# Turned values laid out by group: the moving columns of an attention gather side by side in SBUF

### Which function is being tuned?

```python
k_idx = jnp.argsort(keys, axis=-1)
k_sorted = jnp.take_along_axis(keys, k_idx, axis=-1)
v_sorted = jnp.take_along_axis(v, k_idx[..., None], axis=2)
top_vals = v_sorted[:, :, -k:, :]          # k = 32
bot_vals = v_sorted[:, :, :k, :]
attn_top = jax.nn.softmax(q[..., None] * top_keys[:, :, None, :], axis=-1)
out_top = jnp.einsum('bhsk,bhkd->bhsd', attn_top, top_vals)
...
x = x + 0.5 * ffn0(layernorm(x))
x = x + attn(layernorm(x))
x = x + 0.5 * ffn0(layernorm(x))
x = x + 0.5 * ffn1(layernorm(x))
x = x + scan(layernorm(x))
x = x + 0.5 * ffn1(layernorm(x))
```

### What does the change do?

VectorE's turn writes each group's 32 columns (two value halves `c`, sixteen high parts `a`) next to each other, with the group `g` as the outermost dimension, where before the group was the innermost. VB is f32, so a step from one group to the next is 128 bytes now and was 4; the copies and subtractions that make V3 go over the whole block in either order, and V3 has the same layout in bf16. The gather's moving operand is a run of 32 adjacent bf16 elements, where it was 32 elements with a step of 64 bytes. The stationary operand, the number of instructions and the order of the schedule are the same.

```diff
@@ turn_values (VectorE)
-                vb = VB.rearrange("p (c a g) -> p c a g", c=2, a=16)
+                vb = VB.rearrange("p (g c a) -> p c a g", c=2, a=16)
                 for c in range(2):
                     copied(dve, f"v{c}", b)
                     ins = nc.vector.transpose(vb[:, c, :, :], V[b][s][c].rearrange("p (a b) -> p a b", b=32))
@@ gather (TensorE)
-                v3 = [v.rearrange("p (c a g) -> p c a g", c=2, a=16) for v in V3]
+                v3 = [v.rearrange("p (g ca) -> p g ca", g=G32) for v in V3]
                 ohb = OHB.rearrange("p (k j g) -> p g (k j)", g=G32, k=4)
...
                         ins = nc.tensor.matmul(dst[:, g * 32:(g + 1) * 32], ohb[:, gg],
-                                               v3[k][:, :, :, gg], start=(k == 0), stop=(k == 2))
+                                               v3[k][:, gg, :], start=(k == 0), stop=(k == 2))
```

### What did one profiled run look like?

The page is one execution under the profiler, slowest core; times in us unless marked ns, Lnnn a source line. Parts: engine busy times, 40 slices in busy tenths (PEclk is TensorE's granted clock), DMA queues, the critical chain, the costliest instruction groups (busy, mean ns, idle before and its releaser), DMA issues.

```text
span 628.0 us, 7000 instructions
## 1 busy us (share of the span) xinstructions
PE 560.2 (89%) x2476; PEld 359.7 (57%) x2476; DVE 392.1 (62%) x715; ACT 211.6 (34%) x365; POOL 188.0 (30%) x177
## 2 busy tenths in 40 slices
PE   0789899969999988999999999978866997999997
PEld 0334347526574544867788866744323644578886
DVE  7978995897894483345561385365897667553220
ACT  0332120666556457212461255401224511221220
POOL 1100004033126223307532064437360754710000
PEclk9999999977885689999999999998998998999999
DMA  8600100000000000000200000000000000000000
GB/s 325 215 0 1 50 1 1 1 18 18 1 18 18 1 1 2 0 2 0 89 0 1 2 1 1 0 0 1 1 0 1 1 2 0 1 1 1 33 2 33
DMA packets 7106, 13.18 MB, mean 21 GB/s; under 512 B 2032, under 2 KB 5152, under 8 KB 6560
## 3 DMA queue, kind: packets, MB, share of 16 engines
q1 hardware_dynamic: 4480, 7.43, 3.6%
q10 hardware_dynamic: 2592, 5.30, 2.3%
HBM read 10.64 MB, written 1.05 MB: 19 GB/s over the span
## 4 chain that ended last, share of the span: by engine, by line
PE 71%; DVE 16%; ACT 6%; issue 4%; POOL 2%; DMA 0%; DVEq 0%; SPq 0%; POOLq 0%; ACTq 0%
PE bank L1560 21%; PE bank L1649 19%; PE bank L1766 5%; PE bank L1574 4%; PE bank L1595 4%; PE bank L1707 2%; DVE U L1116 2%; PE bank L1725 2%; PE bank L1607 2%; PE bank L1516 2%; DVE U L1123 2%; DVE U L1446 1%; PE bank L1505 1%; PE bank L1666 1%; DVE XH L1156 1%
## 5 line engine op out<-in xcount | busy, mean ns | idle before, releaser
L780 POOL TENSOR_TENSOR U<-HT,U 128x512 f32<-128x512 f32 x54 | 59.5, 1124 | 76.1 <-DVE HT L1466 34.0
L1766 PE MATMUL bank<-U 128*128 128x512 f32 x96 | 49.9, 626 | 14.1 <-DVE bank L1379 6.3
L1649 PE MATMUL bank<-WDN,HT 128*128 128x256 f32 x256 | 56.6, 379 | 0.0
L1560 PE MATMUL bank<-XTH,WUGH 128*128 128x512 f32 x128 | 55.5, 434 | 0.0
L1311 DVE SCALAR_TENSOR_TENSOR HT<-bank,WSUG,SG 128x512 f32<-128x512 f32 x32 | 23.9, 751 | 48.4 <-PE bank L1560 39.7
L1649 PEld LDWEIGHTS bank<-WDN,HT 128*128 128x128 f32 x256 | 48.5, 190 | 7.9 <-issue 1.4
L1379 DVE TENSOR_TENSOR bank<-bank,U 128x512 f32<-128x512 f32 x54 | 37.6, 698 | 24.4 <-PE bank L1766 20.8
L1560 PE MATMUL bank<-XTL,WUGH 128*128 128x512 f32 x128 | 50.4, 394 | 0.0
L1560 PE MATMUL bank<-XTH,WUGL 128*128 128x512 f32 x128 | 50.3, 393 | 0.0
L794 POOL TENSOR_TENSOR RSTD<-VEPS,NHALF 128x4 f32<-128x4 f32 x12 | 14.0, 1166 | 111.5 <-DVE VEPS L1145 111.5
L1560 PE MATMUL bank<-XT,WGHOST 128*128 128x512 f32 (+1 forms) x96 | 43.0, 596 | 4.7 <-DVE WGHOST L1128 2.1
(11 more groups left out here) (210 smaller groups left out, 1106.8 us busy)
## 6 DMA issues: line engine op xcount, KB each, us to landing
U<-in_w_ug ACTq DMA_DIRECT2D x2, 1024.0 KB, 11.2
U<-in_w_in SPq DMA_DIRECT2D x1, 1344.0 KB, 5.6
U<-in_gu_idx SPq DMA_DIRECT2D x1, 1120.0 KB, 8.8
X<-in_x SPq DMA_DIRECT2D x2, 512.0 KB, 10.5
WDN<-in_w_dn ACTq DMA_DIRECT2D x2, 512.0 KB, 13.9
U<-HT SPq DMA_DIRECT2D x16, 64.0 KB, 2.0
CST<-in_cst ACTq DMA_DIRECT2D x1, 892.0 KB, 11.2
U<-in_down_idx SPq DMA_DIRECT2D x1, 640.0 KB, 19.5
```

The source lines that it names most:

```text
L780: nc.gpsimd.tensor_tensor(W[n % WBUFS].rearrange("p (h c) -> p h c", c=HP), xd, ft.unsqueeze(2).to_broadcast([P, NH, HP]), ALU.mult).then_ ...
L1560: ins = nc.tensor.matmul(dst[0:rows, :], w, xt, start=(t == 0), stop=(t == len(terms) - 1))
L1649: ins = nc.tensor.matmul(dst[:, i * D:(i + 1) * D], lhs(2 * j + i), rhs, start=(m == 0 and i == 0), stop=(m == last and i == 1), skip_grou ...
L1766: done(nc.tensor.matmul(dst[:, :], GM4[:, t, lv, :], W[n % WBUFS] if lv else XDT[b][:, t, :], start=(t == 0 and lv == LEVELS - 1), stop=Tr ...
```

### What were the times without the change?

| | |
|---|---|
| time, median of 3 runs | 633.53 us (630.69 to 635.12) |
| the profiled execution | 629.77 us, its span 628.0 us |
| mean granted TensorE clock | 0.945 of full speed |
| PE (matmul) busy | 560.2 us, 89% |
| PEld (weight load, overlaps PE) busy | 359.7 us, 57% |
| DVE (VectorE) busy | 392.1 us, 62% |
| ACT (ScalarE) busy | 211.6 us, 34% |
| POOL (GpSimd) busy | 188.0 us, 30% |
| chain that ended last, by engine | PE 71%, DVE 16%, ACT 6%, issue 4%, POOL 2% |
| chain, the gather's matmuls (L1574) | 4% of the span |

### What was predicted before the run?

The prediction took TensorE to set the pace in the attention gathers, 142 to 208 us, by spread column reads or instruction issue. From 633.5 us, less 2.5 for the gathers, plus 0.5 for slower transposes, it forecast 631.5 us, range 625 to 636.5.

### Did it help?

About level: a run takes 0.42% less time than it did.

| | before | changed |
|---|---|---|
| time, median of 8 runs each | 632.77 us (630.45 to 635.12) | 630.15 us (627.41 to 631.77) |
| ratio, 95% interval | | 0.9958 (0.9937 to 0.9978) |
| the profiled execution, its span | 629.77 us, 628.0 us | 629.92 us, 628.1 us |
| the gathers' matmuls, busy | 27.1 us | 24.7 us |
| a transpose of VectorE, mean | 691 ns | 1051 ns |

A forecast was written before the change was run, and what follows sets the result against it.

The forecast's parts named there:

- That the gathers lie on the path, and don't go by the clock: Attention gathers, 142 to 208 us: TensorE sets the pace, some 25 us of matmuls on the chain, clock not setting it.
- The size of the saving, 2.5 us: Gather matmuls on TensorE: adjacent moving columns save at most a fifth, 5.2 us; half of that taken, 2.5 us.
- The halving for issue: Gather matmuls: issue of 768 short instructions may set the pace and packing save nothing, so 2.5 of 5.2 us taken.
- That the slower turns cost little: VectorE's eight transposes: spread writes add 0.9 us per turn of 1024 elements, 3.6 us for four, 0.5 on the path.
- The room that was named: Around the gathers: VectorE idle 11.9 us before picking values, ScalarE waiting 11.2 us, so slower turns mostly fit.
- The slower end, 639 us: Transposes double, 5.5 us in all, delaying picking in every group, gathers gain nothing; slower by over 1% had chance 0.1.
- That a gain over 1% is unlikely: Gather matmuls: over 1% needs more than 16 ns saved per matmul, above the fifth; chance 0.2.

### Why was the prediction right, and which of its steps were not?

**Main cause.** The gain comes from TensorE reading the 32 moving columns of each gather matmul side by side. A pair of weight load and matmul, from the start of one matmul to the next, took 68.0 ns before and 61.9 after: 6.1 ns on 384 pairs, or 2.3 us. The medians differ by 2.6 us (632.77 to 630.15 us). With this half of the change alone the kernel took 629.39 us, ratio to before 0.9951 (0.9934 to 0.9967), at 62.4 ns a pair; with VectorE's half alone 633.02 us, ratio 1.0013 (0.9993 to 1.0034), at 69.7 ns a pair. Each figure a pair is from one profiled execution; those of the two halves, which read in the same two ways, differ by 7.3 ns, or 2.8 us. About 0.7 us of the 2.6 may be a higher granted clock (0.945 in the mean, 0.941 in the recorded executions of the kernel before), an estimate from how the time of the kernel before went with its clock.

**That the gathers lie on the path, and don't go by the clock: right, but for a wait that was left out.** The prediction said that what a matmul saves there mostly comes off the end. In the profiled executions it did so only in part: TensorE was busy 2.4 us less from the first gather to the last, and that stretch got 0.7 us shorter. The fourth set's gather waits until its values are split, which begins only when the third gather ends; the splitting ended at 197.05 us before and at 197.01 after, and TensorE, done earlier than before, stood idle for 1.57 us. The prediction had no term for this, and no run takes this wait away. That the pace doesn't go by the clock holds: half a gather took 3.50 us at a granted clock of 1.00 and of 0.50 before, 3.15 and 3.10 after. This left spread reads or the issue of instructions as what sets the pace, and the runs decide for the reads: with the weights adjacent as well the same instructions went at 25.9 ns a pair, 25.3 where the granted clock was 1.00. The Trainium skill, on the page TensorE: Matmul & The Clock Gate, section Back-to-back issue gap, has an issue floor of about 25 ns from one matmul to the next, for up to 64 columns without their weight loads; the 25.3 ns measured here, with a load to each, agree.

**The size of the saving, 2.5 us: right in size by luck, as the step behind it doesn't hold.** The prediction took every streamed column at one price, the moving ones as 32 of 160, at most a fifth of the gathers or 5.2 us, and halved that because issue might set the pace. There is no such share, and issue doesn't set the pace. The four combinations, in ns a pair, from one profiled execution each:

| | weights 64 bytes apart | weights adjacent |
|---|---|---|
| moving columns 64 bytes apart | 68.0 (before) | 56.7 |
| moving columns adjacent | 61.9 (changed) | 25.9 |

Spread weights alone add 36.0 ns, spread moving columns alone 30.8 ns. If they added up, the kernel before would have stood at 92.7 ns; it stood at 68.0. So the two costs mostly hide each other: the change took away the whole 30.8 ns of one operand, and 6.1 of them showed, since the weights still held 61.9. By themselves the 32 moving columns cost more than twice what a fifth of the pace would make them (30.8 ns, and a fifth is 13.6), and beside spread weights they showed less than half of that fifth. The halving for issue happened to stand where the hiding was.

**That the slower turns cost little: right.** The prediction took VectorE's spread writes at 0.9 us more for a turn of 1024 elements; they cost 0.72 us, two transposes at 1051 ns where they took 691, 2.9 us for the four turns. It put 0.5 us of this on the path; the run with the slower turns alone moved by 0.1%, from 0.4 us faster to 2.2 us slower by its interval, which holds 0.5 and 0 alike. The room that was named is there: VectorE was still idle for 11.2 us until the gathers were done.

**The slower end, 639 us, didn't come.** It was to come from transposes twice as long that delay the picking of the gathered values in every set, with gathers that gain nothing. The transposes are longer, but at 1.52 times and not double. The delay needs VectorE to be late, and it is the gathers that are: VectorE waits for them.

**That a gain over 1% is unlikely, as it needs more than 16 ns saved per matmul: right for the change, not for the gathers.** With both operands adjacent, 42.1 ns less a pair than before, the kernel took 624.82 us, ratio 0.9874 (0.9847 to 0.9901). Not all of that is the gathers' own time: beside the changed kernel the profiled execution is 1.9 us shorter from the first gather to the last and 2.7 us behind them, at a granted clock of 0.98 and not 0.93 up to 300 us. That run read other one-hot columns than the group's; a layout that gives the right ones would have to be written by ScalarE's copy or the transfers that place it, and what this would cost wasn't tried.

### What carries over to other kernels?

Where a stream of short matmuls doesn't go by the granted clock, look at how far apart the columns of both operands lie, the weights as well as the moving ones. Spread reads of the two operands hide each other, so packing one shows little (6.1 of 30.8 ns here) until the other is packed too; try both before judging either. A layout that moves the spread from TensorE's reads to another engine's writes costs little as long as that engine waits for TensorE (here 2.9 us of longer transposes, and an end that moved by nothing that can be told from zero). That may change when the matmuls get much shorter: with both operands packed the transposes stood in the chain of waits, 8.6% of it from 140 to 209 us. What they cost there was not measured.

### What did the runs show of the hardware?

Reading 32 bf16 moving columns 64 bytes apart took a weight load and matmul from 25.9 to 56.7 ns, and reading 128 weight columns at that distance took it to 61.9 ns. With the moving columns alone spread the pace was the same at granted clocks of 1.00 and 0.50 (56.6 and 56.5 ns), and nearly so with the weights alone spread (3.15 and 3.10 us for 48 pairs). Only with both adjacent did the clock show, 25.3 ns at 1.00 and 27.1 at 0.50.

With spread weights, a step of 4 or 8 bytes in the moving operand cost 2.8 and 0.8 ns a pair beside the same set at 2 bytes, 16 bytes 3.4, and 32 bytes 8.1. The Trainium skill, on the page Advanced Engine Details and Errata, section SBUF Cachelines, has lines of 16 bytes and a penalty for an access in another line each time; by that the full price would be there at 16 bytes, and here most of what showed came only at 32. Each step was measured once, in a set of its own, and beside spread weights, which hide most of the moving operand's price.

VectorE's transposes of 128x512 f32 took 1051 ns with their columns written 128 bytes apart, 691 ns with the columns side by side.

One thing stays open. With both operands spread, some stretches ran at 57 to 58 ns a pair and the others at 70 to 73: in the kernel before, about the first half of the first set's gather and the second half of the second set's; in the run with VectorE's half alone, the first half of the second set's. These stretches are faster than the 62 ns of spread weights with adjacent moving columns (of which only the first 24 pairs went at 58), and at the level of spread moving columns alone. The clock doesn't tell them apart, since 3.50 and 2.85 us were both measured at 1.00. They are why the mean before is 68.0 and not 71, and no run here shows what sets them.
